# A graph network on one core: first loads divided, last rows in turns of eight, a residual moved from POOL to DVE

**Profile.** The page is one execution under the profiler, slowest core; times in us unless marked ns, Lnnn a source line. Parts: engine busy times, 40 slices in busy tenths (PEclk is TensorE's granted clock), DMA queues, the critical chain, the costliest instruction groups (busy, mean ns, idle before and its releaser), DMA issues. The chain is left out here.

```text
span 6946.9 us, 91781 instructions
## 1 busy us (share of the span) xinstructions
PE 3696.6 (53%) x18382; PEld 2712.5 (39%) x18382; DVE 5020.6 (72%) x15531; ACT 3393.1 (49%) x8205; POOL 4139.4 (60%) x3636
## 2 busy tenths in 40 slices
PE   3877788888567875664353442466975303500000
PEld 1344566666445554443232321455974202400000
DVE  5788689999856655665655665687458787877997
ACT  0022377777757765554544444576332462254333
POOL 3774488888567767776776777000733373466454
PEclk9999999999778986666555555788985555555555
DMA  4200122322244444444566565798964562454332
GB/s 163 90 0 0 38 96 95 97 97 95 84 136 159 159 143 124 122 122 130 160 155 151 169 191 167 275 337 318 319 241 151 180 211 97 140 188 139 97 96 76
DMA packets 445550, 1008.69 MB, mean 145 GB/s; under 512 B 108792, under 2 KB 113911, under 8 KB 445364
## 3 DMA queue, kind: packets, MB, share of 16 engines
q1 hardware_dynamic: 337556, 854.90, 35.3%
q0 software_dynamic: 107808, 151.92, 9.9%
HBM read 519.97 MB, written 493.63 MB: 146 GB/s over the span
## 5 line engine op out<-in xcount | busy, mean ns | idle before, releaser
L525 POOL DMA_INDIRECT xrow<-T,gidx x588 | 616.3, 1048 | 706.5 <-POOLq L548 503.2
L525 POOL DMA_INDIRECT r_X<-E,gidxb x392 | 427.8, 1091 | 151.2 <-issue 108.8
L1428 PE MATMUL r_psO<-bias_L_gnn_b_l,ones 1*128 1x512 f32 x400 | 279.9, 785 | 318.0 <-ACT r_xT L1457 318.0
L986 PE MATMUL psX<-mask,X 128*128 128x512 f32 x784 | 383.6, 613 | 103.0 <-DVE mask L1119 71.3
L1687 PE MATMUL r_psO<-bias_L_gnn_b_l,ones 1*128 1x512 f32 x200 | 203.3, 1116 | 437.7 <-ACT r_z L1725 437.4
L488 ACT ACTIVATE sd<-var,epsc 128x4 f32<-128x4 f32 (+2 forms) x500 | 149.5, 299 | 545.0 <-DVE var L506 446.8
L999 PEld LDWEIGHTS psM<-wrel,eT 128*128 128x128 f32 x3136 | 366.0, 192 | 24.7 <-issue 24.7
L999 PE MATMUL psM<-wrel,eT 128*128 128x128 f32 x3136 | 374.3, 275 | 0.0
L2359 POOL DMA_INDIRECT out_dram<-r_s_res,outidx x200 | 208.6, 1043 | 267.2 <-ACT r_s_res L493 220.7
L1050 ACT COPY eT<-psX 128x1024 f32<-128x1024 f32 x196 | 197.7, 1008 | 286.2 <-PE psM L999 165.9
L1432 PE MATMUL r_psO<-wsage,r_xT 128*128 128x128 f32 x1600 | 335.3, 330 | 0.0
(11 more groups left out here) (413 smaller groups left out, 14331.0 us busy)
## 6 DMA issues: line engine op xcount, KB each, us to landing
T<-r_lin_out SPq DMA_DIRECT2D x100, 544.0 KB
r_s_own<-T SPq DMA_DIRECT2D x150, 272.0 KB, 2.9
AS<-r_acc SPq DMA_DIRECT2D x147, 256.0 KB, 4.3
T<-n_tout SPq DMA_DIRECT2D x50, 544.0 KB, 3.7
r_lin_nodes<-T SPq DMA_DIRECT2D x50, 544.0 KB, 5.9
T<-r_s_tout SPq DMA_DIRECT2D x100, 272.0 KB, 2.1
r_fin_nodes<-T SPq DMA_DIRECT2D x50, 544.0 KB, 3.8
GS<-r_s_acc SPq DMA_DIRECT2D x98, 264.0 KB, 2.1
```

Of the source, the lines that this page charges most:

```text
L525: pool.indirect_dma_start(out=dst, out_offset=None, in_=table, in_offset=bass.IndirectOffsetOnAxis(ap=index, axis=0), bounds_check=last, o ...
L986: m = t.matmul(psX[:, half * 512:(half + 1) * 512], X[:, s.par * TS + k, :], mask[:, k % 2, half * 512:(half + 1) * 512], start=True, stop ...
L1428: t.matmul(ps[:, :, :], ones[0:1, :], biases[f"L1_gnn_b_l{k_}"][0:1, :, :], start=True, stop=False)
```

**Old kernel.**

- time, median of 3 (lowest to highest): 6950.87 us (6946.53 to 6956.91)
- the profiled execution's own time; its span: 6948.61 us; 6946.9 us

**Task.**

```python
def _L0_gnn_ref(h, edge_index, edge_type, W_self, b_self, W_rel, gamma, beta):
    out = h @ W_self.T + b_self
    for rid in range(R):
        w = (edge_type == rid)
        msgs = h[src] * w[:, None] @ W_rel[rid].T
        agg = segment_sum(msgs, dst); deg = segment_sum(w, dst)
        out = out + agg / maximum(deg, 1.0)[:, None]
    x = relu(out)
    return (x - mean(x)) * rsqrt(var(x) + 1e-5) * gamma + beta
...
# last convolution of the fourth block, one head
z = segment_sum(p, dst)
out = segment_sum(h[src] * p[:, None], dst) / (z + 1e-16) + b2
out = (out - mean(out)) * rsqrt(var(out) + 1e-5) * gamma + beta
x = layernorm(x + out)
```

**Change tried.** Three parts. First, the loads: SyncE now issues dst and its neighbour columns first, then the types, then the other edge lists (the sort's two lists among them), each group with a semaphore of its own, and ScalarE issues the weights; DVE's preparation waits for dst alone at first, and the parts that need weights come later.

```diff
-                    sp.wait_ge(s_set, 6)
+                    def ld(done, dst, src, **kw):
+                        sp.dma_start(dst, src, **kw).then_inc(done, 16)
+
+                    def edge_list(done, buf, name):
+                        ld(done, buf[0:P - 1, 0:EPP], a[name][0:(P - 1) * EPP].rearrange("(p t) -> p t", t=EPP))
+                        ld(done, buf[P - 1:P, 0:LASTN], a[name][(P - 1) * EPP:E].rearrange("(p t) -> p t", p=1))
+
+                    sp.wait_ge(s_set, 3)
+                    edge_list(s_dst, dsti, "dst")
+                    ld(s_dst, previ[1:P, :], a["dst"][EPP - 1:E].rearrange("(p t) -> p t", p=1)[:, 0:1 + EPP * (P - 2):EPP].rearrange("p t -> t p"), allow_slow_non_contiguous=True)
+                    ld(s_dst, nexti[0:P - 1, :], a["dst"][EPP:E].rearrange("(p t) -> p t", p=1)[:, 0:1 + EPP * (P - 2):EPP].rearrange("p t -> t p"), allow_slow_non_contiguous=True)
+                    sp.wait_ge(s_set, 4)
+                    edge_list(s_typ, typi, "edge_type_8")
+                    sp.wait_ge(s_set, 8)
+                    for buf, name in ((weight, "edge_weight"), (srcidx, "src"), (keyi, "src"), (desti, "dst")):
+                        edge_list(s_edge, buf, name)
+
+                    sp.wait_ge(s_iota, 1)
+                    sp.dma_start(row_of_node.rearrange("(p t) o -> p (t o)", p=P), nodeid[:, :]).then_inc(s_map, 16)
...
+                @block.tensor
+                def _(pe):
+                    pe.wait_ge(s_iota, 4)
+                    pe.wait_ge(s_bc, 1)
+                    for k in range(2):
+                        m = nc.tensor.matmul(psr[:, k, :], ones[:, :], dg[:, k, :], start=True, stop=True)
+                    m.then_inc(s_ends, 1)
+                    pe.wait_ge(s_ld, PREP_LOADS)
+                    for k in range(R + 8):
+                        m = nc.tensor.transpose(psw[k // 4][:, (k % 4) * P:(k % 4 + 1) * P], wnat[:, k, :], ident[:, :])
+                    m.then_inc(s_wt, 1)
...
-                        sp.dma_start(dst, src, **kw).then_inc(s_ld, 16)
+                        act.dma_start(dst, src, **kw).then_inc(s_ld, 16)
...
-                    dve.wait_ge(s_ld, PREP_LOADS)
+                    ch.link(v.memset(amat[:, :, :], 0.0))
                     dve.wait_ge(s_cl, 3)
                     dve.wait_ge(s_iota, 9)
...
+                    dve.wait_ge(s_dst, 64)
                     ch.link(v.tensor_copy(d[:, :], dsti[:, 0:EPP]))
...
-                    dve.wait_ge(s_wt, 3)
+                    dve.wait_ge(s_ends, 1)
...
+                    dve.wait_ge(s_typ, 32)
+                    ch.link(v.tensor_copy(typ[:, :], typi[:, :]))
...
+                    dve.wait_ge(s_ld, PREP_LOADS)
+                    for k in range(2):
+                        for l in range(2):
+                            ch.mark(v.tensor_scalar(amat[:, k, l * H:(l + 1) * H], heads[:, :], avec[:, 2 * k + l:2 * k + l + 1], None, ALU.mult))
+                    ch.mark(v.tensor_copy(amat[:, 2, 0:1], avec[:, 4:5]))
+                    ch.link(v.tensor_copy(amat[:, 2, H:H + 1], avec[:, 5:6]))
+                    dve.sem_inc(s_am, 1)
...
+                    dve.wait_ge(s_edge, 128)
...
-                    sp.wait_ge(s_set, 2)
-                    for buf, name in ((keyi, "src"), (desti, "dst")):
-                        sp.dma_start(buf[0:P - 1, :], a[name][0:(P - 1) * EPP].rearrange("(p t) -> p t", t=EPP)).then_inc(s_ld, 16)
-                        sp.dma_start(buf[P - 1:P, 0:E - (P - 1) * EPP], a[name][(P - 1) * EPP:E].rearrange("(p t) -> p t", p=1)).then_inc(s_ld, 16)
-
-                    sp.wait_ge(s_set, 3)
+                    sp.wait_ge(s_set, 1)
...
-                    v.memset(keyi[:, :], PAD_KEY).then_inc(s_set, 1)
-                    v.memset(desti[:, :], 0).then_inc(s_set, 1)
                     v.memset(zeros[:, :, :], 0.0).then_inc(s_set, 1)
                     v.memset(noslot[:, :], NSLOT).then_inc(s_set, 1)
-                    dve.wait_ge(s_ld, 64)
                     dve.wait_ge(s_iota, 3)
...
```

```diff
-            psT = [pb(f"psT{i}", [P, TS * P], c) for i in range(2)]
+            psT = pb("psT", [P, TS * P], c)
             psO = [pb(f"psO{i}", [P, TS * P], c) for i in range(2)]
+            psR = pb("psR0", [P, 2, D], c)
+            gammarow, betarow = psR[:, 0, :], psR[:, 1, :]
...
-                    pipelined(sp, [(load, 1), (keep, 1), (store, -3)], ends=3)
+                    pipelined(sp, [(load, 2), (store, -2), (keep, 2)], ends=3)
...
-                    def residual(s):
-
-                        for k in range(TS):
-                            slot_rows_moved(pool, s, k)
-                        nodes_loaded(pool, s)
-                        wait(pool, s_added, free(s, 1))
-                        nc.gpsimd.tensor_tensor(rest[s.par][:, :, :], own[s.par][:, :, :], spread(rows["L0_gnn_beta"], U), ALU.add).then_inc(s_rest, 1)
...
-                    unrolled(pool, [(residual, -1), (fetch_own, 1), (lead_sums, 1), (place_records, 2), (fetch, 3)], ends=3)
+                    unrolled(pool, [(place_records, -1), (fetch, 3), (fetch_own, 1), (lead_sums, 1)], ends=3)
...
-                        wait(pe, s_ev, s.n * 3 + q - 1)
+                        wait(pe, s_ev, s.n * 3 + q)
...
                         for j in range(TS):
-                            m = t.transpose(psT[(s.par + q) % 2][:, j * P:(j + 1) * P], own[s.par][:, g * TS + j, :], ident[:, :])
+                            m = t.transpose(psT[:, j * P:(j + 1) * P], own[s.par][:, g * TS + j, :], ident[:, :])
...
-                    pipelined(pe, [(products(1), 0), (edges(0), 2), (messages(2), 1), (products(2), 0), (edges(1), 2), (turns(1), 1), (messages(3), 1),
-                                   (messages(0), 2), (edges(2), 2), (products(0), 1), (turns(2), 1), (messages(1), 2), (edges(3), 2), (turns(0), 2)], ends=3)
+                    pipelined(pe, [(messages(2), 1), (edges(0), 2), (turns(0), 1), (products(2), 0), (products(0), 1), (messages(3), 1), (turns(1), 1), (edges(1), 2),
+                                   (messages(0), 2), (edges(2), 2), (turns(2), 1), (messages(1), 2), (products(1), 1), (edges(3), 2)], ends=3)
...
-                    pipelined(act, [(first_norm(1), -1), (evacuate_edge(2), 2), (evacuate(1), 1), (second_std, -2), (relu(2), 0), (evacuate_edge(3), 2),
-                                    (evacuate(2), 1), (relu(0), 1), (second_norm(0), -2), (relu(1), 1), (evacuate_edge(0), 3), (second_norm(1), -2), (first_std, 0),
-                                    (evacuate_edge(1), 3), (evacuate(0), 2), (first_norm(0), 0)], ends=3)
+                    pipelined(act, [(first_norm(0), -1), (relu(2), 0), (evacuate(2), 1), (evacuate_edge(2), 2), (first_norm(1), -1), (second_std, -2), (first_std, 0),
+                                    (evacuate_edge(3), 2), (second_norm(0), -2), (evacuate(0), 2), (evacuate_edge(0), 3), (second_norm(1), -2), (evacuate(1), 2),
+                                    (relu(0), 1), (evacuate_edge(1), 3), (relu(1), 1)], ends=3)
...
                     v.memset(acc[:, :, :], 0.0).then_inc(s_set, 1)
+                    v.tensor_copy(gammarow, rows["L0_gnn_gamma"][:, :]).then_inc(s_set, 1)
+                    v.tensor_copy(betarow, rows["L0_gnn_beta"][:, :]).then_inc(s_set, 1)
...
+                    def residual(s):
+
+                        for k in range(TS):
+                            slot_rows_moved(dve, s, k)
+                        nodes_loaded(dve, s)
+                        wait(dve, s_added, free(s, 1))
+                        v.tensor_tensor(rest[s.par][:, :, :], own[s.par][:, :, :], spread(betarow, U), ALU.add).then_inc(s_rest, 1)
...
-                        v.tensor_tensor(zs, zs, spread(rows["L0_gnn_gamma"], U), ALU.mult).then_inc(s_scaled, 1)
+                        v.tensor_tensor(zs, zs, spread(gammarow, U), ALU.mult).then_inc(s_scaled, 1)
...
-                    pipelined(dve, [(masks(2), 2), (scan(3), 1), (second_stats, -2), (masks(3), 2), (add_bias(0), 1), (scan(0), 2), (masks(0), 3),
-                                    (factors(ch2b, 1, s_std2, s_norm2, s_res), -2), (scale, -1), (scan(1), 2), (add_bias(1), 1), (add_rest, -1), (masks(1), 3),
-                                    (first_stats, 0), (add_bias(2), 1), (scan(2), 2), (factors(ch1b, 0, s_std1, s_norm1, s_app1), 0), (add_messages, 1)], ends=3)
+                    pipelined(dve, [(masks(2), 2), (second_stats, -2), (masks(3), 2), (scan(0), 2), (first_stats, 0), (masks(0), 3),
+                                    (factors(ch2b, 1, s_std2, s_norm2, s_res), -2), (add_bias(0), 1), (scan(1), 2), (factors(ch1b, 0, s_std1, s_norm1, s_app1), 0),
+                                    (add_bias(1), 1), (masks(1), 3), (scale, -1), (scan(2), 2), (add_bias(2), 1), (add_rest, -1), (add_messages, 1), (residual, 1),
+                                    (scan(3), 2)], ends=3)
...
```

(136 more changed lines are left out.)

216 lines of the change are left out of this document (114 added, 102 removed).

**Outcome.** The kernel now needs 3.5% less time.

The changed kernel takes 6708.23 us, median of 4 runs (6695.18 to 6723.2), beside 6948.7 us (6943.8 to 6956.91) for the kernel before: ratio 0.9653, 95% interval 0.963 to 0.9677. It is 240.5 us faster. The profiled executions have spans of 6702.1 and 6946.9 us.

What follows compares the result with a forecast made beforehand. DVE was taken to set the first layer's pace, then PE's 18.5 us a step; DVE was 90% busy in the last stage. Savings of 77 + 135 + 40 = 252 us gave 6700 us, 8 in 10 between 6645 and 6780.

Steps and rivals of the forecast that it cites:

- The loads at the start: Start of the kernel: with dst first, DVE begins near 10 us and both its waits shrink, 30 + 10 = 40 us saved.
- DVE's work in the first layer: First layer: DVE makes the residual itself in 1.75 us, loses no 3.9 us, so needs 2.1 us less, 18.1 us a step.
- The step of the first layer: First layer: PE's 18.5 us and hand-overs with ACT become the nearest limit, 19.9 us a step, 77 us saved.
- The last stage: Last stage: eight tiles fall from 20.4 us to 14 with waits; 160 us less 25 for filling and draining, 135 us saved.
- The strongest way to a slower kernel: First layer: three transposes each wait for their copy behind ACT's normalization, 50 x 9 us added, about 7225 us; slower 0.03.

**Why the total was right and two of its terms wrong.**

**The main cause.** The kernel is 240.5 us faster: about 185 us come from its last stage, 17 to 22 from the first layer and some 39 from the divided loads at the start (by the traces; the two parts that were run alone leave the same 39 of the total). That the total was met (6708 us for 6700) is luck, since two misses cancelled: the first layer gave 55 us less than forecast and the last stage 50 us more. In the last stage DVE is 90% busy before and after, and it has less to do for each tile: the new stage alone, put into the kernel before, took 6760.69 us for 6944.46, which is 184 us. A turn of eight tiles takes 12.84 us where two steps of four took 20.4. Two parts of that were measured one by one. With beta and x3 added by DVE again the kernel takes 61.5 us more. With the weighing of the edge rows on POOL again it takes 44 to 51 us more (by the ratios and by the medians), because one DVE instruction a turn then stands still for some 2 us. What is left of the 184 us is for the division that became a changed epsilon and for the small statistics operations, done once for eight tiles; this remainder was not isolated.

The Trainium skill, "SBUF — State Buffer", section "Who interferes with whom", says that a VectorE instruction with two SBUF inputs contends with a GpSimd instruction that reads SBUF, and that the ports which they share are an exclusive lock. The traces agree: a DVE sum of 0.35 us lasted 2.58 us beside POOL's 1.93 us, and in the kernel before a variance operation of 0.17 us lasted 4.06 us beside POOL's residual of 3.44 us. Each of the two ended 0.05 to 0.2 us after POOL's operation:

```profile
1298.31 4.06 DVE L1164 SCALAR_TENSOR_TENSOR var<-ln 128x12 f32<-128x12 f32 x1
1298.88 3.44 POOL L952 TENSOR_TENSOR rest<-own,row_L_gnn_beta 128x1536 f32<-128x1536 f32 x1
```

**The loads at the start, forecast 40 us: right.** DVE started on dst at 13.9 us for 40.8 us before, later than the 10 us forecast, since the load of one of the two neighbour columns needed 6.9 us to issue; and it no longer waited for the sort keys, for which it had waited 9.8 us. The first layer starts 38.9 us earlier.

**DVE's work in the first layer, forecast 18.1 us a step after 20.1: right.** The residual takes 1.75 us on DVE, the stretched variance operation is back at 0.17 us, and over 49 steps DVE is busy 883.4 of 1040.9 us, 18.0 us a step. Before it was 965.1 of 1051.2 us, 19.7 us a step: the 20.1 us applied the 94% of the middle of the stage, where a step takes 21.9 us, to the mean of 21.45 us, which the shorter last steps lower.

**The step of the first layer, forecast 19.9 us: wrong.** It is 21.24 us, and this term gave 22 us in the profiles and 17 to 19 us by the run with the old first layer put back, for 77. The failed step was "PE's 18.5 us of work then becomes the nearest limit, and its hand-overs with ACT, now through a single transpose bank, keep some of the gain". With DVE relieved, what limited was neither PE's work nor the hand-overs through one transpose bank, but a loop through POOL: PE's last edge product frees a buffer, POOL issues four gathers of edge rows and only then four of own rows, the last of these lands, and PE, which has idled 2.7 us for it, makes the transposes that lead to that edge product again. The timeline gives 21.03 us for one turn of the loop. The forecast has no word on the order of POOL's parts. Exchanging the two groups of gathers, one line, took the kernel to 6594.14 us and the step to 18.74 us, with the single bank unchanged and PE 99% and DVE 98% busy. So PE's work, forecast at 18.5 us, became a limit only once the loop was opened, and DVE's stood level with it.

**A second cost, the clock.** In some steps of the changed kernel the sixteen message products after the pause of 2.8 us take 2.81 us for 1.95 and the eight products after them 1.86 us for 1.06, and the granted clock in the stretch from 1295 to 1300 us is 0.66, a mix of the levels of 1.2 and 2.4 GHz; from 1300 to 1305 us it is 1.00 again. The loop is then 22.8 us for 21.0. The starts of the residual show 14 such steps, of 22.6 to 23.1 us, among the 49; at 1.7 us each they are about 24 us, by estimate, of the 55 that the first layer gave too little. Two more profiles of kernels with this same first layer, 6 and 13 us longer there, have 15 and 17. With the own gathers first there is none, and the pause and the lower clock are both gone (1.00 from 1200 to 1300 us). Why a pause of much the same length lowers the clock in one step and not in the next, no run here shows. The timeline of PE in the changed kernel has such a step and then one without the drop, and the stretches show the clock (the last three figures are granted clock, DMA share, GB/s):

```profile
1295.46 2.81 PE L999 MATMUL psM<-wrel,eT 128*128 128x128 f32 x16
1298.07 1.86 PE L1009 MATMUL psO<-wself,xT 128*128 128x128 f32 x8
...
1318.23 1.95 PE L999 MATMUL psM<-wrel,eT 128*128 128x128 f32 x16
1320.02 1.06 PE L1009 MATMUL psO<-wself,xT 128*128 128x128 f32 x8
...
1295.00:1300.00 5.00, 5.00 (x29) 4.96 (x30) 2.57 (x13) 4.20 (x10) 0.98 (x1) 0.66 0.01 1
1300.00:1305.00 5.00, 5.00 (x25) 3.07 (x24) 4.65 (x9) 3.24 (x7) 2.46 (x3) 1.00 0.05 13
```

**The last stage, forecast 135 us: right in kind, too small.** The forecast was 12.8 us of DVE work and 1.2 us of waits a turn; measured are 11.5 us of work (DVE is 90% busy) and 1.3 us of waits, 12.84 us. The work was mis-sized: the 7.7 us that the change takes off were taken from the whole 20.4 us of two steps, of which DVE had worked only 90%, 18.4 us, and then waits were added a second time. The 7.7 us themselves were a little too much, since 18.4 - 11.5 = 6.9 us came off; single durations overlap in the trace, so their sum is more than the busy time. Part of the gain also had a cause that the forecast did not name: in the kernel before, an addition of x3 lasted 1.75 us beside POOL's weighing of the edge rows and 0.69 us without, which is how its mean came to the 1.25 us that were counted. In the turn the miss is 14 - 12.84 = 1.16 us, times 25 is 29 us. Another 25 us had been set aside for filling and draining larger turns, but the time outside the turns hardly grew: 356.4 - 25 x 12.84 = 35 us, where 541.7 - 50 x 10.22 = 31 us.

**The strongest way to a slower kernel, the single transpose bank: did not happen.** It was to cost 50 times 9 us. From 1200 to 1400 us PE's transposes waited for no other work but own rows, 24.3 us in nine waits, and over the whole stage they waited for the copy on ACT four times, 4.8 us in all.

**What to carry to other kernels.**

Before an engine's relief is counted up to the engine next in busy time, follow the loops through each queue: an engine that is 62% busy set the step here, since its order put four gathers that nobody needed soon ahead of four that PE waited for. In a stage whose busiest engine stays at 90%, its work per tile can be summed from the rows and passes into the time almost one to one (2.31 us of 2.45 here), with little to add for waits (1.3 us a turn here) or for filling (35 us for 31). A total that comes out right says nothing of its terms; the start times of instructions that both kernels have split it by stage.

**What the runs showed of the hardware.**

The same gather can take 2.7 or 5.0 us from its issue to PE's use of it, and with gamma and beta in SBUF this hid 2.3 of the 2.6 us by which POOL was delayed. In the slower case it is issued 0.15 us after a 512 KB load, in the faster one 2.9 us after it; that this is the reason was not isolated.
